# Zero-padding the inner dimension of a patch-matrix convolution from 88 to 128 rows

**Profiler page.** One profiled execution on the slowest core, in us unless ns is written; L12 is line 12 of the kernel. 1 busy time (PEld: TensorE's weight loads), 2 busy tenths in 40 slices (PEclk: granted clock), 3 DMA queues, 4 the chain that ended last, 5 costly groups with the idle time before them and its releaser, 6 DMA issues. The chain is left out here.

```text
span 4302.3 us, 38111 instructions
## 1 busy us (share of the span) xinstructions
PE 3678.2 (85%) x10080; PEld 1484.1 (34%) x10080; DVE 3358.8 (78%) x3987; ACT 2386.9 (55%) x4025; POOL 2847.3 (66%) x2326
## 2 busy tenths in 40 slices
PE   6999899999999999999999999998349987585666
PEld 2333333333333333333333333332113325363554
DVE  4999999999999999999999999999710005646565
ACT  5667666667666666766666766665221112424335
POOL 4988999998899998899998889998300000303113
PEclk8999999999999999999999999999755557676666
DMA  2655555556555565555455555455765564100001
GB/s 86 175 158 161 159 168 156 160 174 166 156 169 156 161 171 159 160 155 161 157 161 163 160 152 165 150 156 159 169 169 163 163 159 110 30 15 15 15 1 30
DMA packets 281726, 588.59 MB, mean 137 GB/s; under 512 B 65847, under 2 KB 135098, under 8 KB 280358
## 3 DMA queue, kind: packets, MB, share of 16 engines
q1 hardware_dynamic: 214438, 516.93, 40.8%
q10 hardware_dynamic: 67072, 69.23, 6.2%
HBM read 532.16 MB, written 58.28 MB: 137 GB/s over the span
## 5 line engine op out<-in xcount | busy, mean ns | idle before, releaser
L796 POOL TENSOR_TENSOR prod<-states,c_rows 128x512 f32<-128x512 f32 x1536 | 1920.4, 1270 | 182.6 <-DVE states L726 148.9
L726 DVE TENSOR_TENSOR_SCAN states<-decay,carry,bpsum 128x512 f32<-128x512 f32 x1344 | 1676.7, 1259 | 0.0
L455 PE MATMUL ypsum<-prod,identity 128*128 128x512 f32 x3072 | 1599.8, 604 | 0.5 <-POOL prod L796 0.3
L561 ACT ACTIVATE decay<-delta,decay_rate 128x512 f32<-128x512 f32 x1344 | 934.7, 711 | 312.1 <-DVE states L726 307.7
L706 DVE TENSOR_TENSOR bpsum<-bpsum,dx 128x512 f32<-128x512 f32 x1344 | 904.4, 673 | 139.8 <-PE bpsum L448 125.4
L1641 POOL TENSOR_TENSOR y<-y,b 128x384 f16<-128x384 f16 x64 | 60.9, 951 | 1054.4 <-ACT y L1458 1054.3
L455 PEld LDWEIGHTS ypsum<-prod,identity 128*128 128x128 f32 x3072 | 583.7, 194 | 433.1 <-issue 285.9
L448 PE MATMUL bpsum<-b_rows,select 96*128 96x512 bf16 x1344 | 521.9, 389 | 209.7 <-DVE states L726 206.4
L448 PEld LDWEIGHTS bpsum<-b_rows,select 96*128 96x128 bf16 x1344 | 129.8, 97 | 960.6 <-DVE states L726 670.6
L1048 PE MATMUL convp<-image,patch_w 88*96 88x512 f32 x384 | 328.0, 1057 | 44.4 <-DMA image<-normed_map 44.4
L561 ACT ACTIVATE bpsum<-delta,decay_rate 128x512 f32<-128x512 f32 x192 | 132.6, 691 | 309.3 <-DVE states L726 308.5
(11 more groups left out here) (188 smaller groups left out, 4538.3 us busy)
## 6 DMA issues: line engine op xcount, KB each, us to landing
c_rows<-bc_map SPq DMA_DIRECT2D x512, 512.0 KB, 3.8
c_rows<-bc_map SPq DMA_DIRECT2D x512, 256.0 KB, 4.0
b_wide<-bc_map ACTq DMA_DIRECT2D x128, 256.0 KB, 4.5
image<-normed_map SPq DMA_DIRECT2D x192, 96.1 KB
depthwise_map<-dw_sums ACTq DMA_DIRECT2D x96, 192.0 KB, 2.7
dw_parts<-depthwise_map SPq DMA_DIRECT2D x16, 1152.0 KB, 7.5
b_wide<-bc_map ACTq DMA_DIRECT2D x128, 128.0 KB, 4.3
normed_map<-padded SPq DMA_DIRECT2D x8, 1155.0 KB, 13.8
```

Source lines behind the costliest of these rows:

```text
L455: pe.matmul(ypsum[:, group % Y_BANKS, :], identity[:, :], prod[:, n % P_RING, :], start=s == 0, stop=s == STATES - 1).then_inc(summed, 1)
L561: act.activation(into, delta[k % 2][:, g, :], ACT.Exp, scale=decay_rate[:, ORDER[k][0], g, s:s + 1]).then_inc(done, 1)
L726: dve.tensor_tensor_scan(states[:, n % H_RING, :], by, add, carry[:, at, u:u + 1], ALU.mult, ALU.add).then_inc(scanned, 1)
L796: pool.tensor_tensor(prod[:, n % P_RING, :], states[:, n % H_RING, :], c_rows[:, n // C_STATES % C_RING, n % C_STATES, :], ALU.mult).then_ ...
```

**Old kernel.**

| | before |
|---|---|
| time, median of 3 runs | 4298.84 us (4298.52 to 4301.72) |
| the profiled execution | 4304.14 us, span 4302.3 us |
| TensorE busy, whole span | 3678.2 us (85%) |
| VectorE / ScalarE / GpSimd busy | 3358.8 / 2386.9 / 2847.3 us |
| mean granted TensorE clock, share of full speed | 0.880 |
| convolution matmuls (L1048), start to end | 3181.4 to 3509.4 us |

**Computes.**

```python
def _dwconv(x, w, b):
    y = lax.conv_general_dilated(x, w, window_strides=(1, 1), padding='SAME', feature_group_count=C, dimension_numbers=DN)
    return y + b[None, :, None, None]
x3 = _dwconv(x, w3, b3)
x5 = _dwconv(x, w5, b5)
x7 = _dwconv(x, w7, b7)
combined = jnp.concatenate([x3, x5, x7], axis=1)
out = jnp.einsum('bihw,oi->bohw', combined, wf[:, :, 0, 0]) + bf[None, :, None, None]
```

**Modification.**

`patch_w` and `image` get 128 partitions instead of 88. GpSimd zeroes both tiles once, at the start of the stage, after the memset of `padded`; `zeroed` now counts after the last of them. SyncE waits for it ahead of the first loads of patch matrices. The DMAs still move 88 rows, so rows 88 to 127 stay zero in every slot of both rings, and each matmul now takes all 128 rows. The 96 outputs, the 512 columns and the number of instructions of the convolution are as before.

```diff
--- before.py
+++ after.py
@@ -920,8 +920,8 @@
-            patch_w = tmp("patch_w", [PATCH, W_RING, W_CHANNELS, 2, PATCH_OUT])
-            image = tmp("image", [PATCH, I_RING, BATCH * ROW_BLOCKS, HALF_ROW])
+            patch_w = tmp("patch_w", [128, W_RING, W_CHANNELS, 2, PATCH_OUT])
+            image = tmp("image", [128, I_RING, BATCH * ROW_BLOCKS, HALF_ROW])
@@ -968,7 +968,7 @@
                     def load_patches(j):
                         if j >= W_RING:
                             sp.wait_ge(conv_done, W_CHANNELS * (j - W_RING + 1))
-                        sp.dma_start(patch_w[:, j % W_RING, :, :, :].rearrange("p c t m -> p (c t m)"),
+                        sp.dma_start(patch_w[0:PATCH, j % W_RING, :, :, :].rearrange("p c t m -> p (c t m)"),
@@ -1000,6 +1000,7 @@
                     for tile, src in rest:
                         sp.dma_start(tile, src).then_inc(rest_loaded, 16)
+                    sp.wait_ge(zeroed, 1)
                     for j in range(W_RING):
                         load_patches(j)
@@ -1175,8 +1176,9 @@
                 @block.gpsimd
                 def _(pool):
                     for i in range(2):
-                        last = pool.memset(padded[:, i, :, :, :, :].rearrange("c f r n i -> c (f r n i)"), 0.0)
-                    last.then_inc(zeroed, 1)
+                        pool.memset(padded[:, i, :, :, :, :].rearrange("c f r n i -> c (f r n i)"), 0.0)
+                    pool.memset(patch_w[:, :, :, :, :].rearrange("p j c t m -> p (j c t m)"), 0.0)
+                    pool.memset(image[:, :, :, :].rearrange("p c n i -> p (c n i)"), 0.0).then_inc(zeroed, 1)
```

**Effect.** Run time went down by 2.9%.

The changed kernel takes 4176.43 us (4172.68 to 4179.68), against 4300.1 us before in the same comparison (4298.52 to 4301.72): a ratio of 0.9712, 95% interval 0.9695 to 0.9729. The profiled execution has a span of 4174.6 us, and its mean granted TensorE clock is 0.912 where it was 0.880.

A forecast was written before the change was run, and what follows sets the result against it. TensorE was taken to bound the convolution stage, at half clock for 328 us. The stage was put at 195 us, all others unchanged: 4299 - 133 = 4166 us, range 4135 to 4235 us.

The forecast's parts named there:

- 88 rows set this stage apart, and zero rows count: Convolution matmuls: their 88 used rows keep the clock at 0.50; 128 rows, zeros included, lift it to full.
- no added work of weight: Convolution stage: no matmul or column added; the added memsets cost GpSimd 3.8 us, end before ScalarE needs them, cost nothing.
- 133 us saved: Convolution stage: 384 records need 164 us instead of 328; with half-clock start and waits the stage takes 195 us.
- the DMAs come near, 197 us by their bytes: Convolution stage: it moves 49.39 MB, 170 us at the present mean share, 197 us at 251 GB/s.
- The fear of a clock that falls back on every wait for images: Convolution matmuls: the clock rises but falls back at image waits, losing part of the gain, near 4230 us; no chance given.

**Why the prediction was right, and where its sizes were off.**

**Main cause: the rows in use let TensorE's clock rise, and that shortens a stage that TensorE bounds from 328.0 to 202.6 us.** The kernel went from 4300.1 to 4176.4 us. In the kernel before, the convolution's 384 matmul records ran back to back for 328.0 us at a granted clock of 0.50 (1.2 GHz). With 128 rows, 40 of them zeros, they are at 1.00 (2.4 GHz) within 8 us and cost 179.4 us. With the bigger tiles, the memsets and the wait all kept, but matmuls that read 88 rows, the kernel took 4303.1 us, with 0.50 again. The Trainium skill ("TensorE: Matmul & The Clock Gate", section "What's actually happening") says that the array's clock is held at half by default and that activity releases it. The trace agrees for the start of the changed stage; but the kernel before was busy without a gap for 328 us and was not released, so for these matmuls being busy was not enough.

**Step "88 rows set this stage apart, and zero rows count": right.** 96 rows gave 4181.4 us and 100 rows 4182.3 us, each near the 4176.4 us of 128 rows, while 88 rows with 128 outputs instead of 96 gave 4299.4 us. So it is neither the full array, nor rows times outputs, nor a multiple of 32. Where between 88 and 96 the change comes, and whether it is the same for other types and shapes, was not tried.

**Step "no added work of weight": right.** A record at the full clock is spaced 0.433 us with 128 rows (16 records in 7.09 us, of which the last is 0.59 us long), the same as with 88 rows in the run that switched back to them after the clock was up. The zero rows cost no TensorE time. The two new memsets took 2.03 and 1.98 us on GpSimd (forecast: 3.8 us together) and end at 3075.6 us, while ScalarE needs the first zeros at 3092.6 us.

**Step "133 us saved": the right mechanism, a bit too much.** The stage was put at 195 us: 164 us of records, some 5 us for the half clock at the start, and the rest, some 26 us, for waits for images and a DMA load of up to 197 us at 251 GB/s. It lasts 202.6 us, 179.4 us of records and 23.2 us idle, so 125.4 us are saved. The waits fit what was left for them. The term that was too small is the records, 179.4 instead of 169 us, because the clock did not stay up: after each of four stalls (see the next step) it was at 0.50 for some 3 to 7 us, about 17 us in all. With the four large stores cut into 32 pieces it was at 0.50 only once after the start, for some 3 us, and the records cost 172.5 us. Some 14 us less at half the clock are worth half of that, which is the 6.9 us between the two. Another 2.3 us are the spacing, 0.433 instead of 0.427 us in 384 records.

**Step "the DMAs come near, 197 us by their bytes": not what held the stage.** TensorE did wait for images, but because of what was issued ahead of them. Each of four stores of 1.5 MB (the biased image, issued by SyncE as the image loads are) was followed by an image that took 9.1 to 9.9 us to land (median 4.5 us); TensorE used up the three channels it still had in 5.2 us and idled for 4.27, 4.39, 3.21 and 3.41 us (in the run with 96 rows for 3.84 to 5.54 us). With the same bytes cut into 32 pieces the stage took 186 us at a mean of 264 GB/s and the kernel 4159.3 us. So a stage shorter than the 197 us was there to be had, and about 17 us of the possible gain went to those bursts. Whether the place behind the store in the queue or its bytes under way made the images late was not separated. In the kernel before they cost nothing: the image behind such a store took 7.9 us to land, and three channels at half the clock last 10.2 us. The Trainium skill ("TensorE: Matmul & The Clock Gate", section "HAM oscillation — how this bites in real kernels") describes such a case: waits for DMA between groups of matmuls send the clock back to half. The trace agrees: the stalls of 3.21 us and more did it.

**The fear of a clock that falls back on every wait for images: borne out for the long waits only.** All 19 idle times between matmuls in the changed kernel are waits for images. The 15 of up to 1.17 us left the clock at 1.00, and the four of 3.21 us and more brought it down. With the stores in 32 pieces a wait of 1.98 us brought it down too, and in the run with 100 rows one of 1.51 us did not. With 96 rows or more it came back each time. With 128 rows for the first 48 channels and 88 after, it fell at a stall of 3.70 us, did not come back, and the kernel took 4227.9 us.

By the medians the kernel saves 123.7 us; the profiled execution of the kernel before took 4304.1 us, somewhat more than its median, and between the profiled spans the difference is 127.7 us. The stage saves 125.4 of these 127.7 us. Beside it, 3.5 us were saved behind the first fusion matmul, in stages that the change leaves alone, and the convolution started 0.9 us later; the remaining 0.3 us are spread. No cause was sought for any of these.

**What to carry to other kernels.**

When a stage of matmuls is busy without a gap and the granted clock still reads 0.50, look at how many rows (inputs) its matmuls use, and compare a stage of the same type and columns that does get 1.00; adding zero rows is free in TensorE time, and outputs do not stand in for them. Then look at what the stage will run into at twice the pace: here large stores issued ahead of small loads, harmless before, made stalls that also cost the clock, and cutting them up was worth 17 us more.

**What the runs showed that was not expected.**

The clock of a stage depends on its past. Matmuls with 88 rows stayed at 0.50 for 328 us when they began there. After eight channels with 128 rows, and with no wait over 1.1 us, the same 88-row matmuls ran 352 records at 1.00, and the kernel took 4157.3 us, no slower than the 4159.3 us with 128 rows throughout. So the padding was needed only to raise the clock; where a stall can bring it down, 128 rows throughout also bring it back up, as in the changed kernel, and 88 rows do not.
